# The end of the convolutions and the first recurrent units, written out call by call on each engine

**Profile.** How to read it: one execution, slowest core, us unless ns; L and a number is a source line. 1 busy time by engine, 2 the same in 40 slices (tenths; PEclk the granted TensorE clock), 3 DMA queues, 4 the chain that set the end, 5 groups by cost and what they waited for, 6 DMA issues and landing times. The chain is left out here.

```text
span 1766.0 us, 21955 instructions
## 1 busy us (share of the span) xinstructions
PE 1350.1 (76%) x7148; PEld 972.3 (55%) x7148; DVE 1070.4 (61%) x2344; ACT 760.4 (43%) x1511; POOL 891.4 (50%) x685
## 2 busy tenths in 40 slices
PE   3489999998679984865898954787783069999993
PEld 2356666665434543544566644676673047777672
DVE  4789999995379955988233323888985113323231
ACT  0257777775467742325332323454443024343430
POOL 6756666665232220000578860005365727777877
PEclk9889999999898886986899986998895579999997
DMA  7831111111001115920455531011121135554422
GB/s 64 59 62 49 50 51 45 44 48 48 1 1 60 48 60 102 168 35 17 100 99 83 99 46 48 13 48 60 50 66 53 56 83 83 84 85 72 71 44 25
DMA packets 178463, 105.09 MB, mean 60 GB/s; under 512 B 50853, under 2 KB 166850, under 8 KB 178370
## 3 DMA queue, kind: packets, MB, share of 16 engines
q1 hardware_dynamic: 137922, 74.17, 17.5%
q0 software_dynamic: 40448, 29.78, 14.4%
HBM read 58.60 MB, written 48.12 MB: 60 GB/s over the span
## 5 line engine op out<-in xcount | busy, mean ns | idle before, releaser
L2400 POOL DMA_INDIRECT out_dram<-mo_yo,mo_ids x160 | 250.2, 1564 | 95.5 <-issue 51.0
L259 DVE SCALAR_TENSOR_TENSOR cnx_y<-top_hT,tok_cw,cnx_y 128x1012 f32<-128x1012 f32 (+2 forms) x192 | 252.9, 1356 | 4.9
L1919 POOL DMA_INDIRECT table<-att_rows,att_sloti x128 | 128.8, 1006 | 222.1 <-DVE att_rows L2132 184.0
L2415 ACT ACTIVATE mo_hs<-mo_psh,mo_b 128x512 f32<-128x512 f32 x160 | 110.0, 687 | 188.9 <-PE mo_psh L2467 188.9
L2467 PE MATMUL mo_psh<-mo_xT,mo_w 128*128 128x512 f32 x320 | 147.9, 606 | 9.6 <-DVE mo_gw L2424 4.5
L2478 PE MATMUL mo_pso<-mo_w,mo_hs 128*128 128x128 f32 x1280 | 149.6, 275 | 1.3 <-DVE mo_yo L2435 1.3
L1549 POOL DMA_INDIRECT moe_xg<-xrows,top_idx x64 | 62.1, 970 | 174.5 <-POOLq L42 151.2
L475 PE MATMUL cnx_ps<-cnx_yn,tok_w 128*128 128x512 f32 x256 | 129.6, 630 | 23.8 <-DVE cnx_yn L269 23.8
L2478 PEld LDWEIGHTS mo_pso<-mo_w,mo_hs 128*128 128x128 f32 x1280 | 146.2, 192 | 1.9 <-DVE mo_yo L2435 1.5
L492 PE MATMUL cnx_ps<-cnx_gl,cnx_w2s 128*128 128x256 f32 x512 | 138.5, 397 | 3.6 <-DVE top_hT L289 3.6
L2431 DVE TENSOR_TENSOR mo_yo<-mo_pso,mo_b 128x512 f32<-128x512 f32 x40 | 27.7, 692 | 185.3 <-DMA out_dram<-mo_yo,mo_ids 155.1
(11 more groups left out here) (399 smaller groups left out, 2948.9 us busy)
## 6 DMA issues: line engine op xcount, KB each, us to landing
cnx_inv<-inv SPq DMA_DIRECT2D x32, 512.0 KB, 3.7
table<-sel_empty SPq DMA_DIRECT2D x8, 1370.0 KB, 25.1
mo_xg<-table SPq DMA_DIRECT2D x40, 274.0 KB, 3.2
moe_w<-L_ffn_w_dram SPq DMA_DIRECT2D x32, 256.0 KB, 3.1
ybuf<-cnx_gl SPq DMA_DIRECT2D x8, 512.0 KB, 3.2
xrows<-cnx_gl SPq DMA_DIRECT2D x8, 512.0 KB, 3.3
att_h<-ybuf SPq DMA_DIRECT2D x8, 512.0 KB, 5.0
out_dram<-att_h SPq DMA_DIRECT2D x8, 512.0 KB, 3.1
```

Source lines behind the costliest of these rows:

```text
L259: last = dve.scalar_tensor_tensor(dst[:, :, a:b], src[:, :, a + o:b + o], w["cw"][:, n // NU, t:t + 1], dst[:, :, a:b], ALU.mult, ALU.add)
L1919: pool.indirect_dma_start(table, bass.IndirectOffsetOnAxis(ap=sloti[:, m % 2, q, t:t + 1], axis=0), rows_out[:, m % 2, t, :], None).then_i ...
L2400: pool.indirect_dma_start(out, bass.IndirectOffsetOnAxis(ap=ids[:, i, t:t + 1], axis=0), yo[:, p.u, t, :], None, bounds_check=T - 1, oob_i ...
L2415: act.activation(hs[:, p.u, m, :], psh[:, m, :], ACT.Gelu, bias=b1[:, p.e, m:m + 1])\
```

**Starting point.**

- median of 3 runs: 1762.92 us (1759.77 to 1763.61)
- the profiled execution: 1767.71 us, its span 1766.0 us
- TensorE (PE) busy: 1350.1 us, 76%
- VectorE (DVE) busy: 1070.4 us, 61%
- ScalarE (ACT) busy: 760.4 us, 43%
- GpSimd (POOL) busy: 891.4 us, 50%

**Reference program.**

```python
def _block(x, cw, cb, lg, lb, W1, B1, gw, gb, W2, B2):        # four times
    identity = x
    h = conv1d_depthwise(x, cw, 7 taps) + cb
    h = _layernorm(h, lg, lb)
    h = gelu(h @ W1 + B1)                                      # 128 -> 256
    h = _grn(h, gw, gb)      # scales from the norms of each channel over its sequence
    return identity + h @ W2 + B2

def _L0_attn_ref(x, ...):                                      # x = layernorm(h); h += result
    r = x
    h = _layernorm(x, ln_w, ln_b) @ W_in.T
    xg, v = split(h)
    v = conv1d(v, conv_w, 5 taps) + conv_b
    Be = v.astype(complex64) @ Bn.T
    _, states = associative_scan(Lam * s + Be)                 # along the sequence
    y = (states @ Cc.T).real
    return gelu(xg) * y @ W_out.T + b_out + r
```

**Patch.** The steps now run from -3 to NALL on every engine. What six more steps did is written out as single calls in an order chosen for each engine, with the same functions, and the first recurrent units stand between them: units 0 and 1, the rotation, scan and rotation back of unit 0, and the first half of unit 2. `rest()` goes from recurrent step 3 on, where it went from 2. TensorE's variances and narrowing, one interleaved call in the steps, are separate calls here. ScalarE's copy of unit n >= 2 also waits for `x1` of unit n - 2. The constants of the next stage are written by GpSimd behind recurrent unit 3 instead of ahead of unit 0.

```diff
--- before.py
+++ after.py
@@ -221,8 +221,7 @@
         there = lambda n: 0 <= n < NALL
         loaded = lambda n: 0 <= n < NU
         seqs = lambda ap: ap.rearrange("p (b t) -> p b t", t=SEQ)
-        STEPS = range(-3, NALL + 7)
-
+        
         def unit(n):
             return hT[:, (n % NU) * UNIT:(n % NU + 1) * UNIT]
 
@@ -313,19 +312,42 @@
             dve.tensor_copy(posT[:, :], ps_pos)
             recurrent["angles"](dve)
             recurrent["rotations"](dve)
-            early, rest = lru["vector"](dve)
-            for n in STEPS:
+            for n in range(-3, NALL + 1):
                 step(n)
                 if n == -2:
                     blocks["gained"](dve)
                     blocks["folded"](dve)
-                if n == NALL:
-                    recurrent["parts"](dve)
-                early(n)
-                if n == NALL + 3:
-                    recurrent["turned"](dve)
-                if n == NALL + 5:
-                    recurrent["products"](dve)
+            input_stats, input_factors, input_norm, rotate, scan, rotate_back, rest = lru["vector"](dve)
+
+            norm(NALL - 3)
+            residual(NALL - 6)
+            recurrent["parts"](dve)
+            norm(NALL - 2)
+            residual(NALL - 5)
+            scales(NALL - 4)
+            recurrent["turned"](dve)
+            input_stats(0)
+            norm(NALL - 1)
+            recurrent["products"](dve)
+            input_factors(0)
+            input_norm(0)
+            residual(NALL - 4)
+            scales(NALL - 3)
+            input_stats(1)
+            scales(NALL - 2)
+            residual(NALL - 3)
+            input_factors(1)
+            input_norm(1)
+            scales(NALL - 1)
+            residual(NALL - 2)
+
+            rotate(0)
+            input_stats(2)
+            scan(0)
+            input_factors(2)
+            residual(NALL - 1)
+            rotate_back(0)
+            input_norm(2)
             rest()
 
         @block.scalar
@@ -391,10 +413,42 @@
             recurrent["scalar"](act)
             act.wait_ge(s_eps, 1)
             blocks["scalar"](act)
-            early, rest = lru["scalar"](act)
-            for n in STEPS:
+            for n in range(-3, NALL + 1):
                 step(n)
-                early(n)
+            by_tokens, deviations1, norm_by_channels, with_norm, widened, gate, rest = lru["scalar"](act)
+
+            hidden(NALL - 3, 0, "w0", "gelu0")
+            variances(NALL - 1)
+            hidden(NALL - 3, 1, "w1", "gelu1")
+            by_tokens(0)
+            mean_plus(NALL - 4)
+            squares(NALL - 3, 1)
+            squares(NALL - 3, 0)
+            hidden(NALL - 2, 0, "w0", "gelu0")
+            hidden(NALL - 2, 1, "w1", "gelu1")
+            deviations1(0)
+            squares(NALL - 2, 1)
+            squares(NALL - 2, 0)
+            hidden(NALL - 1, 0, "w0", "gelu0")
+            by_tokens(1)
+            mean_plus(NALL - 3)
+            hidden(NALL - 1, 1, "w1", "gelu1")
+            squares(NALL - 1, 1)
+            squares(NALL - 1, 0)
+            norm_by_channels(0)
+            mean_plus(NALL - 2)
+            deviations1(1)
+            with_norm(0)
+            widened(0)
+            gate(0)
+            mean_plus(NALL - 1)
+
+            by_tokens(2)
+            norm_by_channels(1)
+            with_norm(1)
+            deviations1(2)
+            widened(1)
+            gate(1)
             rest()
 
         @block.gpsimd
@@ -433,16 +487,29 @@
             pool.memset(eps[:, :], 1e-6).then_inc(s_eps, 1)
             pool.wait_ge(s_idx, 1)
             early, rest = lru["gpsimd"](pool)
-            for n in STEPS:
+            for n in range(-3, NALL + 1):
                 gather(n + 3)
                 norms(n - 5)
                 factors(n - 2)
                 scaled(n - 5)
                 early(n)
+
+            norms(NALL - 4)
+            factors(NALL - 1)
+            norms(NALL - 3)
+            scaled(NALL - 4)
+            norms(NALL - 2)
+            scaled(NALL - 3)
+            norms(NALL - 1)
+            scaled(NALL - 2)
+            scaled(NALL - 1)
             rest()
 
         @block.tensor
         def _(pe):
+            none = NALL
+            narrow = lambda n: narrow_and_variances(n, none)
+            variances = lambda n: narrow_and_variances(none, n)
             halves = lambda c: slice(c * 512, (c + 1) * 512)
 
             def embedded(n):
@@ -523,17 +590,42 @@
             pe.wait_ge(s_pos, 16)
             pe.transpose(ps_pos[:, 0:P], posr[:, 0, :], k["ident"][:, :])
             pe.transpose(ps_pos[:, P:SEQ], posr[:, 1, :], k["ident"][:, :]).then_inc(s_tr, 1)
-            early, rest = lru["tensor"](pe)
-            for n in STEPS:
+            for n in range(-3, NALL + 1):
                 step(n)
                 if n == -2:
                     blocks["tensor"](pe)
-                if n == NALL + 2:
-                    pe.wait_ge(S["stc"], NALL)
-                    recurrent["turns"](pe)
-                early(n)
-                if n == NALL + 4:
-                    recurrent["products_of"](pe)
+            by_tokens, norm_by_channels, widen_in, inputs, rest = lru["tensor"](pe)
+
+            widen(NALL - 3, 0, "w0")
+            variances(NALL - 1)
+            narrow(NALL - 5)
+            widen(NALL - 3, 1, "w1")
+            by_tokens(0)
+            means(NALL - 4)
+            pe.wait_ge(S["stc"], NALL)
+            recurrent["turns"](pe)
+            widen(NALL - 2, 0, "w0")
+            by_tokens(1)
+            recurrent["products_of"](pe)
+            widen(NALL - 2, 1, "w1")
+            narrow(NALL - 4)
+            widen(NALL - 1, 0, "w0")
+            means(NALL - 3)
+            widen(NALL - 1, 1, "w1")
+            means(NALL - 2)
+            narrow(NALL - 3)
+            norm_by_channels(0)
+            widen_in(0)
+            means(NALL - 1)
+            narrow(NALL - 2)
+            by_tokens(2)
+            inputs(0)
+
+            norm_by_channels(1)
+            widen_in(1)
+            narrow(NALL - 1)
+            inputs(1)
+            by_tokens(3)
             rest()
 
 
@@ -793,6 +885,7 @@
                 act.wait_ge(S["T1"], n + 1)
                 if n >= 2:
                     act.wait_ge(S["z"], n - 1)
+                    act.wait_ge(S["x1"], n - 1)
                 act.activation(flat(htk[:, n % 2, :, :]), bank(0), ACT.Copy).then_inc(S["htk"], 1)
 
         def norm_by_channels(n):
@@ -878,29 +971,11 @@
             deviations2(d)
             output_norm(d)
 
-        def early(n):
-
-            if n == NALL + 1:
-                act.wait_ge(s_eps, 1)
-                by_tokens(0)
-            if n == NALL + 2:
-                deviations1(0)
-            if n == NALL + 3:
-                by_tokens(1)
-            if n == NALL + 4:
-                norm_by_channels(0)
-            if n == NALL + 5:
-                with_norm(0)
-                deviations1(1)
-            if n == NALL + 6:
-                widened(0)
-                gate(0)
-
         def rest():
-            for n in range(2, LAST):
+            for n in range(3, LAST):
                 step(n, n - 1, n - 3, n - 4)
 
-        return early, rest
+        return by_tokens, deviations1, norm_by_channels, with_norm, widened, gate, rest
 
     def gpsimd(pool):
         def early(n):
@@ -914,13 +989,14 @@
             pool.wait_ge(before["norm"], NALL)
             pool.memset(o[S_:S_ + 1, :], 1.0).then_inc(s_one, 1)
             pool.drain()
-            selection_constants(pool, k, toki, io)
             for n in range(NU):
                 pool.wait_ge(S["t"], n + 1)
                 pool.tensor_tensor(uu[:, n % 2, :], ta[:, n % 2, :], tb[:, n % 2, :], ALU.add).then_inc(S["u"], 1)
                 pool.wait_ge(S["scan"], n + 1)
                 pool.tensor_tensor(seqs(tb[:, n % 2, :]), seqs(uu[:, n % 2, :]), bc(w["sin"][:, :], 1, UB), ALU.mult)\
                     .then_inc(S["q"], 1)
+                if n == 3:
+                    selection_constants(pool, k, toki, io)
 
         return early, rest
 
@@ -1030,23 +1106,11 @@
             input_norm(a)
             logits(e)
 
-        def early(n):
-            if n == NALL + 1:
-                input_stats(0)
-            if n == NALL + 2:
-                input_factors(0)
-                input_norm(0)
-            if n == NALL + 4:
-                input_stats(1)
-            if n == NALL + 5:
-                input_factors(1)
-                input_norm(1)
-
         def rest():
-            for n in range(2, LAST):
+            for n in range(3, LAST):
                 step(n, n - 2, n - 3, n - 4)
 
-        return early, rest
+        return input_stats, input_factors, input_norm, rotate, scan, rotate_back, rest
 
     def tensor(pe):
         tiles = lambda ap, t: ap[:, t * P:(t + 1) * P]
@@ -1151,24 +1215,11 @@
             inputs(b)
             by_tokens(a + 1)
 
-        def early(n):
-            if n == NALL + 1:
```

(15 more changed lines are left out.)

**Predicted.** The prediction took each engine's call order to bound the handover, with TensorE's 54.1 us the nearest bound after the change. 22 to 27 us off there, 2 to 4 us back, later units unchanged: 22 us off, 1741 us, range 1732 to 1752.

**Effect.** Run time went down by 1.3%.

The changed kernel takes 1738.51 us (median of 4 runs, 1733.18 to 1745.30), where the kernel before took 1761.35 us beside it: a ratio of 0.9867, 95% interval 0.9838 to 0.9896, or 18 to 29 us less. Its profiled execution has a span of 1743.6 us where the one before had 1766.0 us; the busy times of the engines are almost the same.

A forecast was written before the change was run, and what follows sets the result against it.

The forecast's parts named there:

- The sum: Whole kernel: handover gain less the loss in the first recurrent unit, 22 us off, giving 1741 us; 0.93 chance of faster.
- The reading of the wait: Handover: call order bounds it; third last unit's normalisation stood behind the first input statistics, TensorE idle 8.29, then 9.83 us.
- The size of the handover: From the parts to the first rotation: 52 to 57 us in place of 79.0, so 22 to 27 us off.
- The give-back: First recurrent unit: the last unit's narrowing, now behind the first inputs, gives back 2 to 4 us.
- The constants: GpSimd: some 9 us of selection constants, moved behind the fourth unit, fit into its idle time.
- The other side: Calls written too early in an engine's order: three new waits, some 10 us each, end at 1770 us; slower 0.03.

**Why the prediction was right, and where it was not.**

**The sum.** I forecast 1741 us from 1762.92, 22 us off. Measured were 1738.51 us beside 1761.35 us, a ratio of 0.9867. In the two traces 19.8 us went in the handover, the stretch from the last matmul that centres a convolution unit (420.2 us before) to the first rotation of the recurrence (497.7 us before), and 2.2 us from the first to the last rotation. I had forecast 22 to 27 us off in the handover and 2 to 4 us more in the recurrence. The handover gave less than that, the recurrence none of its loss, and that the sum came so close is luck of these two misses.

**The main cause** of the gain is where VectorE's list had its first recurrent calls. The statistics of the first recurrent unit stood at the end of the first emptying step and waited 6.28 us for ScalarE's copy, which came behind eight squares; the factors stood one step later and waited 7.17 us for ScalarE's square roots. Each engine takes its calls in the written order, so a normalisation and a residual of the convolutions were held up behind each of these two waits. TensorE waited for the two normalisations 8.29 and 9.83 us, and the next activations on ScalarE came late in turn. With nothing changed but these VectorE calls (statistics, factors and input normalisation of the first unit), each moved one step later, the handover was 64.4 us in place of 77.5 us and the kernel took 1752.68 us, a ratio of 0.9927: 13.1 us off the handover, where the whole change took 19.8 us off. The calls held up were ready: put ahead of the statistics, the first of the two normalisations started 3.7 us after the last centering and not 17.9 us. The Trainium skill says on its page "PSUM — Partial Sum Buffer", section "Engine vs sequencer instructions", that the queues of ScalarE, VectorE and GpSimd are strictly first in, first out. By that rule a waiting call delays all behind it, ready or not, and this case's traces agree, with 6.28 us of wait ahead of a normalisation whose data were there.

**The reading of the wait.** I named the late normalisation as what the tail waits for. It was what TensorE waited for, but it wasn't the limit: with only the last two normalisations moved early in the kernel before, that of the last unit came 20 us sooner, TensorE waited 7.20 and 7.45 us for the residuals instead, and the time stayed (1765.50 us, ratio 1.0008, 0.9991 to 1.0024). The block was the pair of recurrent calls ahead of both. I had seen the 6.28 us ahead of those statistics and given it as the reason, but put the remedy in the wrong call. I also called the unit the third last; the normalisation for which TensorE waited 8.29 us is that of the second last. Early normalisations are still part of the whole: made late again in the changed kernel they cost 7.7 us of the handover.

**The size of the handover.** I estimated 52 to 57 us, taking TensorE's 54.1 us of busy time as the nearest bound. From the mark that I used (1.5 us ahead of the last centering) the changed kernel takes 59.2 us, so 19.8 us came off and not 22 to 27. This is the term that I mis-sized. What I missed is a call that the new order itself puts late: ScalarE's 0.26 us copy of the last mean stood behind a table load and the gate, and TensorE's first recurrent inputs waited 2.21 us for it and then ran 1.7 us longer. With that copy put ahead of the widened copies the handover fell from 57.7 to 54.0 us, which is 55.5 us from my mark and inside my range, and the kernel took 1731.18 us, a ratio of 0.9797. The busy time that I took as a bound wasn't fixed either. From the last centering it fell from 52.6 to 47.8 us, of which 4.2 us is work that moved: the last unit's narrowing went out (5.23 us) and eight transposes came in (1.04 us).

**The give-back.** I expected 2 to 4 us back, as the last unit's narrowing lies behind the first inputs. Against the kernel before none is to be seen: from the first to the last rotation the changed kernel takes 141.1 us, before 143.3 us. But the same calls vary there by more. In four kernels that have no convolution left in this stretch on TensorE and keep the old recurrence, it took 143.3, 142.6 and 142.6 us at a granted clock of 0.88 and 139.8 us at 0.90. The kernel without interleaving, whose last narrowing also comes earlier, took 138.5 us. A give-back of 1 to 3 us can lie under that spread, and so can the 2.2 us of gain; neither is shown.

**The constants.** I wrote that GpSimd's 9 us of constants, moved behind the fourth unit, fit into idle time and gave them no gain. In their new place they cost nothing that the trace shows: GpSimd is idle 5.87 us behind them. But in the old place they would have hurt the new kernel. With only them put back, GpSimd's first sum came 7.5 us late, the last rotation 3.0 us late, and the kernel took 1749.47 us, a ratio of 0.9923, so the cost lies between 3 and 8 us. In the kernel before, GpSimd was idle 6.56 us after the constants, so the place cost nothing there; the move pays once the first unit starts sooner.

**The interleaving.** With the same convolution order and all recurrent calls in one group behind it the handover was 69.0 us and the kernel took 1750.67 us. So the recurrent work in the gaps is worth 11.3 us of the handover, 8.7 us by the last rotation. These parts don't add: 7.7 for the normalisations, 11.3 for the interleaving and 13.1 for the blocked calls overlap. How the remaining 6.7 us of the handover divide among the engines' orders stays open. TensorE's narrowing behind both halves of the widening, added to VectorE's moved calls, gave none of it (65.4 us against 64.4 us), and no run leaves out ScalarE's added wait for `x1`.

**The other side.** I named as the danger a call written too early, with three new waits of some 10 us ending at 1770 us. One such place was there, the widened copies and the gate ahead of the copy of the mean, and cost 3.7 us. TensorE's longest wait in the new handover is another, 3.29 us for the first activation of the last unit, which stands behind a table load on ScalarE; no run moves it.

**What to carry to other kernels.**

Where two stages meet on engines that take their calls in order, look in each engine's list for the call of the new stage that waits longest, and move that call behind the old stage's calls that are ready; here, moving one ready call ahead of it only handed the wait to the next ready call. Judge a wait by trying what stands behind it too, since the profile names for a wait only what came last. After such a change look again for short calls behind table loads and for work that the old idle time had hidden, as both came onto the path here when the first unit started sooner.

**What the runs showed of the hardware.**

TensorE's idle time costs a second time through its clock. With the two normalisations alone moved, TensorE was at a granted clock of 1.00 up to 424.2 us, did nothing from 426.2 to 433.4 us, and then ran the narrowing at 0.60 (windows of that kernel; PEclk is the granted clock):

```profile
core 0: us, PE busy (x) PEld busy (x) DVE busy (x) ACT busy (x) POOL busy (x), PEclk, DMA share, GB/s
415.00:424.20 9.20, 8.79 (x49) 6.90 (x49) 1.93 (x5) 5.70 (x21) 4.98 (x5) 1.00 0.08 28
426.20:433.38 7.18, 0.00 (x1) 0.04 (x1) 4.59 (x18) 3.34 (x10) 1.64 (x1) 0.86 0.07 28
433.38:439.50 6.12, 6.12 (x19) 4.96 (x19) 0.00 (x0) 0.00 (x0) 0.00 (x0) 0.60 0.01 3
```

In the kernel after sixteen matmuls of the same shape, with no wait ahead of them, ran at 1.00:

```profile
428.50:432.30 3.80, 3.80 (x19) 3.37 (x19) 1.19 (x2) 2.57 (x10) 2.31 (x2) 1.00 0.00 0
```

They took 6.10 us behind the idle stretch and 3.70 us without it; a granted clock of 1.00 is the level of 2.4 GHz, and 0.60 a mixture near the level of 1.2 GHz. The Trainium skill, page "TensorE: Matmul & The Clock Gate", section "What's actually happening", tells of these two levels and that recent activity sets them, and these rows agree. Over a whole stretch the same shows between the first and the last rotation, where the same recurrence kept TensorE busy 130.4 us at a granted clock of 0.88 in the kernel before and 126.9 us at 0.90 with only VectorE's first recurrent calls moved.
